# Router scores with the tokens streamed instead of loaded, filler matmuls in the second norm, and a first expert step that reads its weights by register

### Which function is being tuned?

```python
def attention(x):                     # x normalised over its 64 channels at each position
    q, k, v = Wqkv @ x + bqkv         # 8 heads of 8 channels
    attn = softmax(q @ k.T)           # 8 x 8 per head, over channels, summed over the 1024 positions
    return Wout @ (attn @ v) + bout

x = x + attention(_ln_c(x))
t = tokens(x)                         # (8, 1024, 64)
xn = _ln_t(t)                         # the second norm, over the 64 channels of each token
logits = mean(xn, axis=tokens) @ Wr + br                       # one routing per image, 8 experts
r = softmax(logits); r = softmax(r * min(1, capacity / load))
w, i = top_k(r, 2); w = softmax(w)
y = sum(w[k] * (gelu(xn @ W1[i[k]] + b1[i[k]]) @ W2[i[k]] + b2[i[k]]) for k in (0, 1))
out = t + layer_norm(y + xn) * gamma + beta                    # the third norm
```

### What does the change do?

- scores(p) loads the router weights (now 32 columns, half of them zeros) and streams T: four products of 256 columns, each into its own strip of 32 partitions. ScalarE copies the result to a new tile SR (evac_scores), and two TensorE transposes per pair (turn_scores) bring it back to tokens on partitions. weigh_scores is one operation per pair instead of one per two pairs.
- TensorE's order around the second norm is new, with ten 512-column bf16 filler matmuls (fill) between its steps. The seeds of the logits (brz) are multiplied ahead of spread2. keep_awake does 6 instead of 8.
- residual1(2) and residual1(3) each come one turned_stats earlier, and conv(2, 1) ahead of turn_t(1, 0).
- The first step takes its weights straight from w1hl at a register's address (first_up) with ST as the streamed operand; ScalarE's copy of the first weights is gone, and GpSimd no longer copies those of (0, 1).
- wk, the mix weights, are written before normal2(1, 1) and the remaining indices.
- down is split by image, the second step's up and the first down alternate, and spread2(3, b) comes after the third up instead of the first.

```diff
-        wrbd = sb("wrbd", [P, 2 * E])
+        wrbd = sb("wrbd", [P, 32])
+        SR = sb("SR", [P, 2, 2 * P])
...
-        rb = [[pB[:, 0:HALF], pB[:, HALF:N]], [pM[:, :], pS[:, :]], [pC[:, 0:HALF], pC[:, HALF:N]], [pM[:, :], pS[:, :]]]
+        rb = [[pB[:, HALF:N], pA[:, HALF:N]], [pS[:, :], pM[:, :]], [pC[:, 0:HALF], pC[:, HALF:N]], [pS[:, :], pM[:, :]]]
...
+            def evac_scores(p):
+                act.wait_ge(s["st"], p + 1)
+                if p >= 2:
+                    act.wait_ge(s["sc"], p - 1)
+                nc.scalar.copy(SR[:, p % 2, :], ps_st[:, 0:2 * P]).then_inc(s["sr"], 1)
...
+            for p in range(NP):
+                evac_scores(p)
             act.wait_ge(s["w2p"], 1)
             nc.scalar.copy(w2c[:, :], ps_w2).then_inc(s["w2v"], 1)
             round_hi(0, 0)
-            round_hi(0, 1)
             act.wait_ge(s["rx1"], 1)
             nc.scalar.activation(rout[:, 2, :], rout[:, 1, :], ACT.Exp).then_inc(s["rexp1"], 1)
+            round_hi(0, 1)
...
-            nc.scalar.copy(w1g[:, 0, 0, 0, :, :], w1hl[:, bass.ds(first[0, 0], 1), :, :]).then_inc(s["w1g_first"], 1)
...
-            for k, b in ((0, 1), (1, 0), (1, 1)):
-                experts[k][b] = load_expert(0, k, b)
-                gather_w1(0, k, b, experts[k][b])
-            experts[0][0] = load_expert(0, 0, 0)
+            for b in range(2):
+                experts[1][b] = load_expert(0, 1, b)
+                gather_w1(0, 1, b, experts[1][b])
+            for b in range(2):
+                experts[0][b] = load_expert(0, 0, b)
...
-                dve.wait_ge(s["sc"], NP)
+                dve.wait_ge(s["sc"], 2 * g + 2)
                 dve.wait_ge(s["pow2"], 1)
-                cols = slice(2 * g * P, (2 * g + 2) * P)
-                nc.vector.tensor_tensor(sw[:, cols].rearrange("p (k e) -> p k e", e=E),
-                                        ps_sc[:, cols].rearrange("p (k e) -> p k e", e=E),
...
+                for p in range(2 * g, 2 * g + 2):
+                    src = ps_sc[g][:, p % 2 * 2 * P:(p % 2 + 1) * 2 * P].rearrange("p (j r) -> p j r", r=32)[:, :, 0:2 * E]
+                    last = nc.vector.tensor_tensor(sw[:, p * P:(p + 1) * P].rearrange("p (j h e) -> p j h e", h=2, e=E),
...
             turned_stats(0, 1)
+            residual1(2)
             turned_stats(1, 0)
-            residual1(2)
+            residual1(3)
             turned_stats(1, 1)
-            residual1(3)
...
-                for j in range(CH):
-                    last = mm(ps_sc[:, p * P + j * 2 * E:p * P + (j + 1) * 2 * E], T[:, p, j * P:(j + 1) * P], wrbd[:, :],
+                    pe.wait_ge(s["sr"], p)
+                for q in range(4):
+                    chunks = T[:, p, :].rearrange("p (b q n) -> p q b n", b=2, q=4)[:, q]
+                    last = mm(ps_st[32 * q:32 * (q + 1), 0:2 * P].rearrange("p (b n) -> p b n", b=2), wrbd[:, :], chunks,
                               start=True, stop=True)
+                last.then_inc(s["st"], 1)
+
+            def turn_scores(p):
+                pe.wait_ge(s["sr"], p + 1)
+                pe.wait_ge(s["cbs"], p // 2 + 1)
+                pe.wait_ge(s["mts"], p // 2 + 1)
+                for b in range(2):
+                    at = (p % 2 * 2 + b) * P
+                    last = nc.tensor.transpose(ps_sc[p // 2][:, at:at + P], SR[:, p % 2, b * P:(b + 1) * P], cf("ident"))
                 last.then_inc(s["sc"], 1)
...
+            def fill(n):
+
+                pe.wait_ge(s["w1h"], 2)
+                pe.wait_ge(s["w1f"], 2)
+                for _ in range(n):
+                    mm(ps_w2, wz[:, 0:P], wz[:, :], start=True, stop=True)
...
             conv(2, 0)
+            conv(2, 1)
             turn_t(1, 0)
-            conv(2, 1)
+            scores(0)
             conv(3, 0)
             turn_t(1, 1)
+            fill(1)
             conv(3, 1)
-            scores(0)
+            turn_scores(0)
+            scores(1)
+            fill(1)
+            turn_t(2, 0)
+            fill(1)
+            turn_t(2, 1)
+            fill(1)
+            turn_scores(1)
+            scores(2)
+            turn_t(3, 0)
+            fill(1)
+            turn_t(3, 1)
+            fill(1)
+            turn_scores(2)
+            scores(3)
+            fill(2)
             centre_w2()
-            for p in range(2, NP):
-                for b in range(2):
-                    turn_t(p, b)
-                scores(p - 1)
-            scores(3)
+            turn_scores(3)
+            bias_logits(0)
+            bias_logits(1)
             spread2(0, 0)
             logits(0)
             logits(1)
...
+            def first_up(b):
+
+                pe.wait_ge(s["top"], 1)
+                expert = nc.tensor.value_load(i8[0:1, b, 0:1], min_val=0, max_val=E - 1)
+                if b == 0:
+                    pe.wait_ge(s_st[0], 64)
+                for a in range(2):
+                    for h in range(2):
+                        cols = slice(h * HALF, (h + 1) * HALF)
+                        last = mm(h_ps[b][:, cols], w1hl[:, bass.ds(expert, 1), a, :], ST[:, b, cols],
+                                  start=(a == 0), stop=(a == 1))
+                last.then_inc(s["mm1"], 1)
...
+            def down(step, b):
                 p, k = step // TOP, step % TOP
-                if k == 0:
-                    residual3(p)
-                pe.wait_ge(s["gelu"], 2 * (step + 1))
-                pe.wait_ge(s["g2"], 2 * (step + 1))
-                for b in range(2):
-                    for h in range(2):
-                        last = mm(half(y_ps[:, b * HALF:(b + 1) * HALF], h), w2g[:, p % 2, b, k, :],
-                                  H[:, step % 2, b, h * HALF:(h + 1) * HALF],
-                                  start=False, stop=(k == TOP - 1))
-                    if b == 0 and between:
-                        between()
-                last.then_inc(s["mm2"], 1)
+                pe.wait_ge(s["gelu"], 2 * step + b + 1)
+                pe.wait_ge(s["g2"], 2 * step + b + 1)
+                for h in range(2):
+                    last = mm(half(y_ps[:, b * HALF:(b + 1) * HALF], h), w2g[:, p % 2, b, k, :],
+                              H[:, step % 2, b, h * HALF:(h + 1) * HALF],
+                              start=False, stop=(k == TOP - 1))
+                if b == 1:
+                    last.then_inc(s["mm2"], 1)
...
+            for b in range(2):
+                first_up(b)
+            up(1, 0)
+            residual3(0)
+            down(0, 0)
+            up(1, 1)
+            down(0, 1)
+
+            for step in range(2, TOP * NP + 4):
```

More of the change, by code:

```diff
@@ L191, in build_program @@
         ps_w2 = pB[:, HALF:N]
-        ps_sc = pM
+        ps_st, ps_sc = pM, [pS, pB]
         ps_rt3 = [q[0:3 * G2, 0:P // 2].bitcast(BF16) for q in (pS, pS, pS, pB)]
         rb3 = [[pS[:, :], pS[:, :]]] * (NP - 1) + [[pB[:, HALF:N], pA[:, HALF:N]]]
-        ps_lg = [pS, pA[:, 0:HALF]]
+        ps_lg = [pM, pA[:, 0:HALF]]
         s_cst, s_cstb, s_wsm, s_w12 = sem("s_cst"), sem("s_cstb"), sem("s_wsm"), sem("s_w12")
@@ L207, in build_program @@
         names = ("ones wz iota onesm brzz brz wrz wrd w1f wcp wcv bvz bvd gram gs tb u p1 p1s s_ps sms exs a_sb b1 b1s mt mts "
-                 "cbs conv t w1p w1h w1l w2p w2v pow1 tt bt sc red2 pow2 rb uf hi lo lgm lg lr rexp1 rexp2 "
-                 "half_tanh rx1 rx2 rx3 wkd top w1g_first w1g "
+                 "cbs conv t st sr w1p w1h w1l w2p w2v pow1 tt bt sc red2 pow2 rb uf hi lo lgm lg lr rexp1 rexp2 "
+                 "half_tanh rx1 rx2 rx3 wkd top w1g "
                  "g2 b1d c2d mm1 gelu mm2 zs sq3 row3 rw3 mom3 red3 pow3 s3 rt3 rr3 rb3 vv tbeta dve pool").split()
@@ L361, in first_expert @@
             def first_expert(k, b):
-                if (k, b) not in first:
-                    first[k, b] = nc.scalar.value_load(i8[0:1, b, k:k + 1], min_val=0, max_val=E - 1)
-                return first[k, b]
+                act.wait_ge(s["top"], 1)
+                return nc.scalar.value_load(i8[0:1, b, k:k + 1], min_val=0, max_val=E - 1)
             def gelu_bias(p, k, b):
@@ L637, in weigh_scores @@
             def weigh_scores(g):
-                dve.wait_ge(s["sc"], NP)
+                dve.wait_ge(s["sc"], 2 * g + 2)
                 dve.wait_ge(s["pow2"], 1)
-                cols = slice(2 * g * P, (2 * g + 2) * P)
-                nc.vector.tensor_tensor(sw[:, cols].rearrange("p (k e) -> p k e", e=E),
-                                        ps_sc[:, cols].rearrange("p (k e) -> p k e", e=E),
-                                        r2[:, 2 * g:2 * g + 2, :].rearrange("p n k -> p (n k)").unsqueeze(2)
-                                        .broadcast_to([P, 2 * G2, E]), ALU.mult).then_inc(s["lgm"], 1)
+                for p in range(2 * g, 2 * g + 2):
+                    src = ps_sc[g][:, p % 2 * 2 * P:(p % 2 + 1) * 2 * P].rearrange("p (j r) -> p j r", r=32)[:, :, 0:2 * E]
```

(106 more changed lines are left out.)

### What did one profiled run look like?

One profiled execution on the slowest core, in us unless ns is written; L12 is line 12 of the kernel. 1 busy time (PEld: TensorE's weight loads), 2 busy tenths in 40 slices (PEclk: granted clock), 3 DMA queues, 4 the chain that ended last, 5 costly groups with the idle time before them and its releaser, 6 DMA issues.

```text
span 121.7 us, 2299 instructions
## 1 busy us (share of the span) xinstructions
PE 106.6 (88%) x785; PEld 64.5 (53%) x785; DVE 70.9 (58%) x256; ACT 46.6 (38%) x79; POOL 32.7 (27%) x78
## 2 busy tenths in 40 slices
PE   5988989989998999999999888898999999998300
PEld 2345779973722999999869444223233333334100
DVE  0399998647876423551346889915416625659850
ACT  0007343554300010000206167999788589350000
POOL 5000030000300000000033064599828090194210
PEclk9999999999999955555559999999999999999985
DMA  3999990000000000000000700642800005107346
GB/s 72 337 420 370 324 285 6 0 0 0 5 0 0 0 0 5 0 0 0 0 0 5 171 6 0 156 106 59 201 4 0 0 5 139 33 7 166 86 98 160
DMA packets 6314, 9.82 MB, mean 81 GB/s; under 512 B 928, under 2 KB 3232, under 8 KB 6304
## 3 DMA queue, kind: packets, MB, share of 16 engines
q1 hardware_dynamic: 4784, 6.77, 20.6%
q10 hardware_dynamic: 1520, 2.92, 7.4%
HBM read 5.49 MB, written 2.10 MB: 62 GB/s over the span
## 4 chain that ended last, share of the span: by engine, by line
PE 59%; DVE 18%; ACT 7%; issue 4%; DMA 3%; POOLq 2%; POOL 1%; ACTq 1%; DVEq 0%
PE pM L954 10%; PE pC L1144 9%; PE pA L944 5%; PE pC L932 5%; DMA XT<-x_tok_dram 3%; PE pS L873 3%; PE pA L883 3%; PE pB L873 3%; DVE bst L558 3%; PE pB L996 3%; PE pM L961 2%; ACT SQ L391 2%; PE pA L1117 2%; PE pB L1028 2%; ACT U L278 2%
## 5 line engine op out<-in xcount | busy, mean ns | idle before, releaser
L442 POOL TENSOR_TENSOR LO<-UF,HI 128x512 f16<-128x512 f32 x8 | 9.2, 1162 | 32.5 <-ACT HI L306 32.2
L1144 PE MATMUL pC<-H,w2g 128*64 128x512 f32 x64 | 15.7, 602 | 0.0
L954 PEld LDWEIGHTS pM<-wrbd,T 128*128 128x128 f32 x64 | 12.3, 298 | 0.8 <-issue 0.8
L626 DVE BATCH_NORM_STATS2 bst<-pA 128x6 f32<-128x128 f32 x32 | 7.0, 285 | 9.4 <-PE pA L944 9.2
L306 ACT CAST HI<-UF 128x512 f16<-128x512 f32 x8 | 4.7, 617 | 19.9 <-DVE UF L657 19.9
L954 PE MATMUL pM<-wrbd,T 128*128 128x16 f32 x64 | 12.2, 342 | 0.0
L558 DVE BATCH_NORM_STATS2 bst<-XT 128x6 f32<-128x128 f32 x32 | 7.1, 282 | 5.0 <-DMA XT<-x_tok_dram 5.0
L1036 PE MATMUL pM<-wz 128*128 128x512 bf16 x25 | 7.7, 473 | 1.3 <-POOL wz L435 1.3
L228 POOL TENSOR_TENSOR XT<-XT,T 128x512 f32<-128x512 f32 x6 | 7.5, 1268 | 4.0 <-DVE XT L835 4.0
L811 DVE TENSOR_SCALAR U<-pC,c,wsm 128x512 f32<-128x512 f32 x8 | 6.2, 801 | 3.8 <-PE pC L1144 3.4
L448 POOL TENSOR_TENSOR w1hl<-SQ,w1hl 128x512 f16<-128x512 f32 x2 | 2.3, 1162 | 22.0 <-ACT SQ L301 22.0
(11 more groups left out here) (206 smaller groups left out, 192.4 us busy)
## 6 DMA issues: line engine op xcount, KB each, us to landing
out_dram<-XT SPq DMA_DIRECT2D x14, 128.0 KB, 2.4
XT<-x_tok_dram SPq DMA_DIRECT2D x2, 512.0 KB, 9.0
X<-x_cha_dram SPq DMA_DIRECT2D x8, 128.0 KB, 9.9
X<-x_cha_dram ACTq DMA_DIRECT2D x8, 128.0 KB, 10.4
ST<-HI SPq DMA_DIRECT2D x8, 128.0 KB, 2.4
ST<-LO SPq DMA_DIRECT2D x8, 128.0 KB, 2.4
XT<-x_tok_dram SPq DMA_DIRECT2D x2, 256.0 KB, 4.7
XT<-x_tok_dram ACTq DMA_DIRECT2D x2, 256.0 KB, 4.9
```

The lines of the kernel that those rows point to most:

```text
L442: nc.gpsimd.tensor_tensor(LO[:, p, cols], UF[:, p, cols], HI[:, p, cols], ALU.subtract).then_inc(s["lo"], 1)
L626: last = nc.vector.bn_stats(bst2[:, p, j, :], tt[:, j * P:(j + 1) * P].rearrange("p (h c) -> p c h", h=2))
L954: last = mm(ps_sc[:, p * P + j * 2 * E:p * P + (j + 1) * 2 * E], T[:, p, j * P:(j + 1) * P], wrbd[:, :], start=True, stop=True)
L1144: last = mm(half(y_ps[:, b * HALF:(b + 1) * HALF], h), w2g[:, p % 2, b, k, :], H[:, step % 2, b, h * HALF:(h + 1) * HALF], start=False, st ...
```

### What were the times without the change?

| | |
|---|---|
| median of 3 runs | 123.66 us (123.48 to 125.14) |
| profiled execution, its own time | 123.52 us |
| its span, mean granted clock | 121.7 us, 0.9 |
| PE, PEld busy | 106.6 us (88%), 64.5 us (53%) |
| DVE, ACT, POOL busy | 70.9, 46.6, 32.7 us |

### What was expected?

It took TensorE, never idle from 39.5 to 64.2 us and mostly at half clock, with load-bound scores, as the bound. 123.7 - 11 + 1.5 - 0.5 was written as near 113.5 us; forecast 113.3 us, range 110.5 to 117.5.

### What happened to the run time?

The changed kernel takes 117.72 us (median of 10 executions, 116.09 to 118.65) against 123.67 us before (median of 10, 121.72 to 125.14); all ten times lie below all ten of before. The prediction was 113.3 us with a range of 110.5 to 117.5, so the direction was right, the time lies just above the range, and the gain of 5.9 us was a good half of the 10.4 us forecast. The profiled execution took 116.22 us, with a span of 114.4 us. The ten times spread over 2.6 us, and the mean granted clock goes with them: the executions at 116.1 us have 0.982 to 0.984, those from 116.8 us up 0.957 to 0.970.

A forecast was written before the change was run, and what follows sets the result against it.

The forecast's parts named there:

- 11 us less 1.5 us held back for ScalarE's round trips and a slow stretch: Up to the second UF: 11 us gained, 1.5 us given back for ScalarE's SR round trips and part at half clock.
- the scores at 4 us: Second norm on TensorE: all four pairs' scores, with two transposes a pair, fall from about 12 to about 4 us.
- ten fillers at 2 us: Second norm on TensorE: ten filler matmuls between its steps add about 2 us at full clock.
- the third norm's product of the same form: Row used to size the new scores: four products of 256 columns into 32-partition strips take 0.64 us.
- the rest moves up unchanged: Behind the first up: apart from 0.5 us for mix weights and split downs, everything starts earlier with its distances kept.
- Earlier mix weights and the split downs may bring 0.5 us: Steps after the first up: writing wk earlier and splitting down by image may save 0.5 us.
- the first step: First up: gains little; ScalarE's copy goes, but ST lands 2.4 us after issue, about when the copied weights were ready.

### Why the prediction had the direction and not the size

- **What made the kernel faster.** Streaming T, the tokens, through TensorE instead of loading them. Before, TensorE was never idle from 39.5 to 64.2 us and the start of the second UF (the normalised tokens) waited for it; the scores took 12.2 us of that, and the granted clock was at its lower level, 1.2 GHz, from 43 to 63 us. After, the four pairs' scores take 2.6 us and their eight transposes about 1.6, the clock stays at 2.4 GHz, and the second UF starts at 51.67 instead of 64.23 us: 12.6 us. The forecast had 11 us less 1.5 us held back for ScalarE's round trips and a slow stretch; neither cost came, and the first spread of the deviations ended at 49.05 us where 50 was forecast. It sized the scores at 4 us, which is what they and their transposes took, and ten fillers at 2 us, where the code has eight that took 1.9. Its terms, 123.7 - 11 + 1.5 - 0.5, add up to 113.7 and not to the 113.5 written, and 113.3 was forecast; that difference decides nothing.
- **Which part of it held the clock.** The scores' new form, with the order of TensorE's steps that came with it, and not the fillers. Without its eight fillers the clock of the changed kernel stays at 1.00 from 40 to 57 us and the second UF comes another 1.7 us earlier (50.01 us). With ten fillers and the old scores it still falls, between 41 and 42 us and again at 55, both times behind score products, and that kernel takes 120.6 us (118.6 to 127.3). The new form was never run in the old order, so the two are not separated. The Trainium skill ("TensorE: Matmul & The Clock Gate", Part 1) says that the default state is throttled and that activity releases it, with a monitor that watches how busy TensorE is. The traces agree as far as the clock falls behind idle stretches; but in the old form it fell to 0.50 (1.2 GHz) with TensorE's row of busy time full, 4.00 us of 4 from 40 to 44 us. A full busy row in the profile did not keep it there, and the measurement decides.
- **Why a strip product is cheap.** Four products of 256 columns took 0.64 us together although the trace has eight records of 0.38 to 0.40 us for them. The Trainium skill ("TensorEngine Tiling (Array Packing)", Key Properties) says that different tiles of the array can load and multiply in parallel; these records agree. The forecast had sized the scores by the third norm's product of the same form, also 0.64 us, and that was the right row.
- **The step that failed: "the rest moves up unchanged".** The prediction took everything behind the first up (the first product with the experts' weights) as a block. It moved 11.7 us up to the third step's up, and only 7.3 us from that step's gelu on. The diff moves the fourth pair's spread from behind the first up to behind the third. VectorE worked in the order of its code: it stood 5.77 us in front of UF of that pair, and the gelu biases b1s of all later steps, which stand behind it on VectorE though they do not need it, came at 72.19 us; ScalarE waited 2.95 us for them. With the spread alone moved into TensorE's 2.06 us of idle time the span was 111.6 us against 114.4 and the kernel took 113.11 us. This is the main cause of the missing gain: 2.8 of the 4.4 us. The rest of the 4.4 us is seen and not tested: ScalarE reached the third step's gelu late, because the second half of the second step's up, which the diff puts behind the residual and half of the first down, made it wait 2.63 us. The move was in the diff and was listed in the description of the change; no term of the sum was given to it.
- **A term of the wrong sign: "Earlier mix weights and the split downs may bring 0.5 us".** The tanh that wk (the mix weights) needs comes behind the first gelu on ScalarE. Ahead of the second pair's UF, wk made VectorE stand 2.80 us for it. With wk alone put back behind the remaining indices the kernel took 115.02 us, with a span of 113.2 us: the early place cost 1.2 us. The split downs, and the order of ups and downs that goes with them, were not tried alone; the 2.63 us above speak against a gain there.
- **A term near enough: the first step.** The forecast was that ST, the stacked HI and LO, lands about when the copied weights were ready. The distance from the second UF to the first up grew from 5.9 to 6.9 us, as LO's transfer took 3.42 us where 2.4, the median, was assumed. With the old first step the first up came 1.8 us earlier, but the span did not fall, so this loss did not reach the end in that trace.
- **Times above the profiled one.** The changed kernel's median is 1.5 us above its profiled execution. Its slower executions have a mean clock of 0.957 to 0.970 against 0.982 to 0.984. With fillers in the two idle stretches around the first step all four executions lay between 115.99 and 116.61 us at the same span. The loss of the clock behind idle stretches of about 2 us, now that TensorE waits there, is the likely cause of that 1.5 us, though no trace shows it in the changed kernel itself; the prediction had looked for a clock loss only in the second norm. With the spread moved into the second of these stretches the four executions also lay close together, 112.92 to 113.38, and with wk put back, which cut that stretch to 0.64 us, from 114.97 to 115.63; the first stretch was still 2.04 and 1.58 us there. That makes the second the nearer suspect, although without the eight fillers of the second norm the clock fell behind the first, then 2.10 us long.

### What carries over to other kernels?

When a stage gets 10 us shorter, go through every wait behind it and every instruction that the diff moves, and ask what stands behind it in the same engine's order: here two spreads, moved two steps later, held up biases that had nothing to do with them. Idle time of the engine is the place for such work: look for the bracketed waits in its timeline and put it there. And for a product whose result has few columns, compare both ways round before adding fillers: here the small operand loaded and the large one streamed took 0.64 us a pair, and about 0.4 us for the two transposes back, against 1.96 us at the upper clock and 3.43 at the lower.

### What did the runs show of the hardware that was not expected?

- The granted clock fell while TensorE was busy without a gap, behind 16-column products with their 128x128 loads and during the 64-column products of centre_w2: 0.91 from 42 to 43 us and 0.50 from 43 us on in the kernel before. It came back at 63 us, in a stretch of 256-column products and spreads.
- With ten 512-column bf16 fillers spread over the same products the clock fell at 41.5 us, when one of them had run, was back at 48 us, and fell again at 55 us, when nine had run.
- An idle stretch of 2.48 us was followed by the lower clock (1.00 from 61 to 62 us, 0.50 from 63 to 64), and one of 2.10 us likewise, but in the profiled execution of the change stretches of 1.59 and 2.06 us were not, nor was one of 2.04 us in the kernel with the spread moved.
